# Attention scores contracted in two strips of 64 rows, with Q and K features dealt to the rows anew

### What is the reference?

```python
# x (4, 2048, 512), ctx (4, 77, 512); H = 16 heads, DK = 32 features each; all float32
x = x + tanh(g_xattn) * xattn(layernorm(x), ctx, ctx, mask)
x = x + tanh(g_ffn) * ffn(layernorm(x))         # fake-quantised gated FFN, I = 1408

def xattn(q, k, v, mask):
    query, key, value = heads(q @ wq.T + bq), heads(k @ wk.T + bk), heads(v @ wv.T + bv)
    scores = einsum('bhqd,bhkd->bhqk', query, key) / sqrt(DK)
    attn = softmax(where(mask == 0, -1e9, scores), axis=-1)
    return merge_heads(einsum('bhqk,bhkd->bhqd', attn, value)) @ wo.T + bo
```

### Which lines change?

A half still fills two banks, one for each strip of 64 rows. The mask is put in first, with one matmul for each bank over 128 rows. Then each of the half's three products of each of its two groups becomes two matmuls over 64 rows by 154 columns (two heads), one for each strip, in turn. A half has 12 such matmuls and 2 for the mask, where it had 6 of 128 rows by 308 columns and 2 for the mask. The rows of wq, wk and their biases are loaded in another order, so that the banks hold the heads in the order that the softmax expects. These loads are made of four transfers each instead of one.

```diff
+HALF = P // 2
+HK2 = GK // 2
...
-            sp.dma_start(swk[:], by_block(wk)).then_inc(wk_in, 16)
+            def load_by_head(into, w, landed):
+
+                parts = w.rearrange("(u r v q) k -> u r q v k", u=2, r=2, v=2)
+                for r in range(2):
+                    for u in range(2):
+                        sp.dma_start(into[r * HALF:(r + 1) * HALF, 2 * u:2 * u + 2, :],
+                                     parts[u, r]).then_inc(landed, 16)
+            load_by_head(swk, wk, wk_in)
...
-            sp.dma_start(swq[:], by_block(wq)).then_inc(wq_in, 16)
+            load_by_head(swq, wq, wq_in)
...
-                sp.dma_start(bq_sb[:], bq.rearrange("(m p) -> p m", p=P)).then_inc(small_in, 16)
-                sp.dma_start(bk_sb[:], bk.rearrange("(m p) -> p m", p=P)).then_inc(small_in, 16)
+                for into, one in ((bq_sb, bq), (bk_sb, bk)):
+                    parts = one.rearrange("(u r v q) -> u r q v", u=2, r=2, v=2)
+                    for r in range(2):
+                        for u in range(2):
+                            sp.dma_start(into[r * HALF:(r + 1) * HALF, 2 * u:2 * u + 2],
+                                         parts[u, r]).then_inc(small_in, 16)
...
-                for b in range(2):
-                    g = 2 * hh + b
-                    psum = score[:, 2 * (half % 2) + b, :GK]
-                    js = slice(j * P, (j + 1) * P)
-                    three(psum, qT_hi[:, g, js], qT_lo[:, g, js], Kbd[:, 0, g, :], Kbd[:, 1, g, :], True, False)
-                    m = at_index(maskb, 1, 4 * slot(c, CB) + j)
-                    last = nc.tensor.matmul(psum.rearrange("p (h k) -> p h k", k=KEYS), identb[:],
-                                            m.unsqueeze(1).to_broadcast([P, HG, KEYS]), start=False, stop=True)
+                js = slice(j * P, (j + 1) * P)
+                banks = [score[:, 2 * (half % 2) + r, :GK] for r in range(2)]
+                m = at_index(maskb, 1, 4 * slot(c, CB) + j)
+                for psum in banks:
+                    nc.tensor.matmul(psum.rearrange("p (h k) -> p h k", k=KEYS), identb[:],
+                                     m.unsqueeze(1).to_broadcast([P, HG, KEYS]), start=True, stop=False)
+                for v in range(2):
+                    g = 2 * hh + v
+                    for q, k in ((qT_hi, 0), (qT_hi, 1), (qT_lo, 0)):
+                        for r, psum in enumerate(banks):
+                            rows = slice(r * HALF, (r + 1) * HALF)
+                            last = nc.tensor.matmul(psum[:, v * HK2:(v + 1) * HK2], q[rows, g, js],
+                                                    Kbd[rows, k, g, r * HK2:(r + 1) * HK2],
+                                                    start=False, stop=(v == 1 and q is qT_lo))
```

More of the change, by code:

```diff
@@ L486, in _ @@
             pe.wait_ge(const_made, 2)
-            pe.wait_ge(wk_in, 16)
+            pe.wait_ge(wk_in, 64)
             transposed(swk, P, DB)
@@ L492, in _ @@
             transposed(swv, P, DB)
-            pe.wait_ge(wq_in, 16)
+            pe.wait_ge(wq_in, 64)
             transposed(swq, P, DB)
@@ L721, in _ @@
             nc_a = nc.scalar
-            act.wait_ge(small_in, 128)
+            act.wait_ge(small_in, 224)
             nc_a.activation(gates[:, 2:4], gates[:, 2:4], ACT.Sigmoid).then_inc(gates_made, 1)
```

### Where does the old version spend its time?

How to read it: one execution, slowest core, us unless ns; L and a number is a source line. 1 busy time by engine, 2 the same in 40 slices (tenths; PEclk the granted TensorE clock), 3 DMA queues, 4 the chain that set the end, 5 groups by cost and what they waited for, 6 DMA issues and landing times. The chain is left out here.

```text
span 1376.4 us, 20603 instructions
## 1 busy us (share of the span) xinstructions
PE 1313.2 (95%) x6566; PEld 847.0 (62%) x6614; DVE 1069.0 (78%) x1647; ACT 670.9 (49%) x910; POOL 343.8 (25%) x124
## 2 busy tenths in 40 slices
PE   6989999999999999999999997899999999799887
PEld 4677777778778778777777775344444444344333
DVE  5879779879878878977987975688888888755454
ACT  3444663564464465465456444444444444554452
POOL 4032233123123133223313321000000000067666
PEclk9999999999999999999999999899999999999999
DMA  7553223223134233322322302355445544399995
GB/s 232 200 185 102 68 98 102 66 98 119 49 100 131 60 102 103 95 79 98 109 71 98 109 20 96 136 201 209 185 189 198 198 176 172 134 359 361 357 365 218
DMA packets 47748, 208.17 MB, mean 151 GB/s; under 512 B 11126, under 2 KB 11638, under 8 KB 35447
## 3 DMA queue, kind: packets, MB, share of 16 engines
q1 hardware_dynamic: 47719, 207.79, 42.7%
HBM read 120.59 MB, written 84.61 MB: 149 GB/s over the span
## 5 line engine op out<-in xcount | busy, mean ns | idle before, releaser
L429 POOL TENSOR_TENSOR Pr<-Pr,ri 128x1232 f32<-128x1232 f32 x64 | 144.2, 2254 | 591.4 <-DVE ri L1056 591.4
L673 PE MATMUL work<-xqT,W_T 128*128 128x512 bf16 x998 | 233.0, 383 | 3.5 <-ACT xqT L878 1.6
L673 PEld LDWEIGHTS work<-xqT,W_T 128*128 128x128 bf16 x1024 | 97.7, 98 | 127.7 <-DVE hs L1245 12.6
L587 PE MATMUL work<-PT,Vbd 103*128 103x512 f32 (+1 forms) x384 | 175.9, 594 | 0.0
L707 PE MATMUL work<-Wd_T,hq 128*128 128x512 bf16 x689 | 157.5, 388 | 15.5 <-DVE hq L1295 14.4
L885 ACT ACTIVATE sil<-work,wsc 128x512 f32<-128x512 f32 x128 | 88.0, 688 | 122.3 <-PE work L673 120.4
L773 ACT ACTIVATE Pr<-Pr 128x1232 f32<-128x1232 f32 x64 | 78.9, 1232 | 115.1 <-DVE Pr L1043 115.1
L707 PEld LDWEIGHTS work<-Wd_T,hq 128*128 128x128 bf16 x704 | 69.2, 100 | 104.2 <-issue 23.4
L1033 DVE TENSOR_REDUCE mx<-score 128x8 f32<-128x616 f32 x128 | 100.4, 793 | 40.6 <-PE score L576 40.0
L452 POOL TENSOR_TENSOR y<-y,x 128x1024 f32<-128x1024 f32 x32 | 111.7, 3492 | 66.1 <-DVE y L1301 66.1
L1245 DVE SCALAR_TENSOR_TENSOR hs<-work,wsc,sil 128x512 f32<-128x512 f32 x128 | 94.5, 747 | 42.5 <-ACT sil L885 40.6
(11 more groups left out here) (137 smaller groups left out, 2486.8 us busy)
## 6 DMA issues: line engine op xcount, KB each, us to landing
hl<-h_dram SPq DMA_DIRECT2D x30, 1408.0 KB, 8.9
h_dram<-hs SPq DMA_DIRECT2D x60, 512.0 KB, 3.3
Kbd<-kimg_dram SPq DMA_DIRECT2D x15, 1232.0 KB, 6.8
xs<-in_x SPq DMA_DIRECT2D x16, 1024.0 KB, 4.8
x_dram<-xs SPq DMA_DIRECT2D x16, 1024.0 KB, 8.6
x<-x_dram SPq DMA_DIRECT2D x16, 1024.0 KB, 5.2
out_x<-y SPq DMA_DIRECT2D x32, 512.0 KB, 5.3
h_dram<-hs SPq DMA_DIRECT2D x30, 384.0 KB, 2.9
```

The source lines that it names most:

```text
L429: nc.gpsimd.tensor_tensor(pr, pr, ri[:, j % 2, :].unsqueeze(2).to_broadcast([P, H, KEYS]), ALU.mult).then_inc(p_made, 1)
L587: last = nc.tensor.matmul(work[:, g, :], Vbd[:w, 3 * g + r, :], PT[:w, 3 * g + r, :], start=(r == 0), stop=(r == 2))
L673: last = nc.tensor.matmul(psum, W_T[:, k, kb, it * P:(it + 1) * P], xqT[:, half, kb, :], start=(kb == 0), stop=(kb == DB - 1))
```

### How fast was the old version?

| | |
|---|---|
| Measured time, median of 3 (lowest to highest) | 1378.05 us (1377.46 to 1380.34) |
| Span of the profiled execution | 1376.4 us |
| TensorE matmul busy | 1313.2 us, 95% |
| TensorE weight load busy | 847.0 us, 62% |
| VectorE busy | 1069.0 us, 78% |
| ScalarE busy | 670.9 us, 49% |

### What did the forecast say?

TensorE was taken to bound attention. Each half would fall from 1.22 to 1.10 us (pairs 0.72, mask 0.28, passing 0.10), saving 15 us over 128 halves, against perhaps 1 us of setup: 1363 us, range 1338 to 1420.

### Faster or slower?

The kernel now needs 1.5% more time.

| | before | after |
|---|---|---|
| Time, median of 4 (lowest to highest) | 1379.19 us (1377.46 to 1381.86) | 1398.13 us (1396.18 to 1405.61) |
| Ratio, 95% interval | | 1.0147 (1.0118 to 1.0175) |
| Span of the profiled execution | 1376.4 us | 1396.1 us |

What follows compares the result with a forecast made beforehand.

Steps and rivals of the forecast that it cites:

- the sign: Whole kernel: chances 0.53 faster by over 0.2%, 0.07 within 0.2%, 0.40 slower by over 0.2%.
- What bounds the stage: Attention stage: TensorE bounds it, busy 40.00 and 39.75 of 40 us, VectorE only 34.10 and 35.17.
- The strips run side by side: Score products: two strips run at once, a pair taking 0.12 us, six pairs 0.72 us a half.
- The rival that the prediction named: Score halves: strips' weight loads do not overlap, 0.38 us more a half, about 1427 us; slower overall had 0.40.
- The prediction's 0.07 us for a short bf16 matmul: Pace of eight short bf16 matmuls with loads, used to support twelve strips 0.06 us apart.
- The crossings: Each score half: passing between whole-array and strip matmuls adds 0.10 us.
- The half before: One score half before the change: eight matmuls take 1.22 us, 156 us over 128 halves.
- The setup: Loads at kernel start: the added setup transfers may cost 1 us.

### Why was the prediction wrong on the sign?

The main cause: each half of the scores now passes from whole-array matmuls to strips of 64 rows and back, and these crossings cost more than the strips save. With the strips alone, and the loads of before, the kernel took 1392.13 us against 1379.19, 12.9 us more. Adding two more crossings to each of the 128 halves, with the same instructions, added 29.9 us: 0.117 us for a crossing, 0.23 us a half. The new loads of wq, wk and the biases cost another 5.0 us when they alone were put in (1384.17 us). The two make 17.9 of the 18.9 us.

**What bounds the stage: right.** The prediction said that TensorE bounds attention and that VectorE has room. After the change TensorE is busy for 39.75 of 40 us there, and VectorE for 32.95.

**The strips run side by side: right.** It put a pair of strips at 0.12 us; the trace shows 0.11. The same twelve products over whole rows, which cannot run side by side, also took 0.11 us each, not each pair, and made the kernel 1435.60 us, 37.5 us more than the changed one. The rival that the prediction named, weight loads of two strips that do not overlap, is thereby not what made it slower. The Trainium skill says the same: by "TensorE: Matmul & The Clock Gate", section "The mechanism", weight loads overlap with running matmuls when their row groups differ. The trace agrees, with two loads of 188 ns in a pair of 0.11 us. Where that page of the Trainium skill says "only when row_grp differs", the trace does not agree: before the change, weights of all 128 rows were loaded under a running matmul of all 128 rows, both starting at 491.88 us. The prediction's 0.07 us for a short bf16 matmul, on which it leaned for the pair, was read too high: in the trace before, 0.45 us pass from the first of the eight to the matmul behind them (450.58 to 451.03 us), 0.056 us each.

**The crossings: the step that failed.** The prediction allowed 0.10 us a half for passing to strips and back. With four crossings in a half instead of two the kernel took 29.9 us more, 0.23 us for two. In the trace the weight loads stop at each: the first strip's load follows an idle 0.26 us, and behind the last strips the next weights are loaded only 0.21 us after the last strips' matmuls began, where before they were loaded under the last matmul of the half. The page "TensorEngine Tiling (Array Packing)" of the Trainium skill, section "Key Properties", states that changing the tiling mode drains TensorE; the trace agrees in that at a crossing the next weights are loaded only as the next matmul starts, and two more crossings cost 0.117 us each.

**The half before: too dear in the sum.** The prediction took 1.22 us, from the shown start of the first product to the next transposes. The first product is shown to start early, over the transposes ahead of it. The seven matmuls behind it took 1.00 us (441.21 to 442.21), 0.143 us each, so eight cost 1.14 us. The 0.08 us too many made 10 us of gain in 128 halves that was never there.

**The mask first: not priced.** With the mask behind the strips, and the rest as changed, the kernel took 1390.37 us, 7.8 us less than the changed 1398.13, of which 0.7 us lay in the setup: some 0.05 us a half. It is part of the crossing's price. The first weights behind the strips are not loaded ahead: six float32 products with V took 2.85 us behind strips and 2.74 us behind the mask, sixteen float32 transposes 1.95 to 1.99 against 1.91 us, but eight bf16 transposes 0.62 against 0.61 us. So a crossing costs more when float32 weights come next than when the mask's bf16 ones do.

**The setup: mis-sized.** It was put at 1 us and measured 5.0 us. The setup has twelve more transfers in one queue, and with the new loads alone the last small one, for which ScalarE waits before its other work, began at 19.59 us in place of 13.64.

**The sum by measured terms**, for a half: 1.14 us before, less 0.18 us (six products at 0.14 us against six pairs at 0.11), plus 0.23 for two crossings, plus 0.05 for what the mask first leaves behind the strips, is 1.24 us. The strips alone cost 12.9 us over 128 halves, 0.10 us on 1.14: 1.24 us as well. With 5.0 us of setup the sum gives 1397 us; 1398.13 were measured.

### What carries over to other kernels?

Strips of the array pay when enough of them follow each other: at 0.03 us saved by a pair and 0.28 us for the two crossings that would be nine or ten pairs in a visit, which is an estimate from these runs; none of them tried it. Count the crossings between whole-array and strip matmuls, two for each visit, and set what they cost against what a visit saves: here 0.23 to 0.28 us against 0.18 us. See which weights come right behind the strips: bf16 ones made the crossing cheaper. Price a stretch of matmuls by the distance of starts within it and not from the first start that the timeline shows, and count the transfers that stand in one queue ahead of the one that the setup waits for.

### What did the runs show of the hardware?

A weight load of 64 rows takes as long as one of 128 rows, by the groups of weight loads of the changed kernel (186 to 188 ns, against 190 ns before):

```profile
L595 PEld LDWEIGHTS score<-Kbd,qT_hi 64*128 64x128 f32 x1024 | 76.9, 186 | 33.5 <-issue 33.5
...
L595 PEld LDWEIGHTS score<-Kbd,qT_lo 64*128 64x128 f32 x512 | 48.9, 188 | 0.0
```

And halving the columns of a float32 product from 308 to 154 took it only from 0.14 to 0.11 us a matmul with weights of its own for each. What I had not expected is that a crossing's price hangs on the weights that come next: with the mask's bf16 matmuls behind the strips rather than ahead of them, a half took about 0.05 us less, and nothing less (1.68 us in both) where bf16 transposes followed the strips anyway.
